# Node fusion in two column halves, up projection in two row halves, its bias on GpSimd, one expert product moved ahead of the normalisation

### Which function is being tuned?

```python
# gnn, x is the layer norm of the input, 12500 x 256
node_feat = relu(x @ W_down.T + b_down)                       # 64 wide
time_feat = relu(edge_attr @ W_time.T + b_time)               # 64 wide, by edge
node_time_feat = segment_sum(time_feat, src) / maximum(counts, 1)[:, None]
fused = relu(concatenate([node_feat, node_time_feat]) @ W_fusion.T + b_fusion)   # 64
x1 = x_input + x + fused @ W_up.T + b_up                      # 256
# ffn, y is the layer norm of x1
shared = relu(relu(y @ sW1 + sb1) @ sW2 + sb2) @ sW3 + sb3    # 256 -> 256 -> 128 -> 256
experts = relu(relu(y @ eW1 + eb1) @ eW2 + eb2) @ eW3 + eb3   # four of 256 -> 128 -> 64 -> 256
out = x1 + shared + sum_of_the_top_2_experts_by_softmax(y @ gW + gb)
```

### What does the change do?

The 64-wide fusion result of a group no longer lies in 64 partitions by up to 512 columns. Its first two tiles lie in partitions 0 to 63 and its last two in partitions 64 to 127, by 256 columns. The fusion matmul becomes two, each writing one half of the output partitions; the sum and the ReLU work on 128 by 256. The up projection keeps its four matmuls a group; each now reads 64 rows, alternately the lower and the upper, and `wu` is held twice, once in each half. The bias row is gone: GpSimd adds `b_u` to `xs` (128 by 1024) once the group before has been normed. VectorE makes the first expert product between the variance and the normalisation. The store to and load from `fused_node` follow the new layout.

```diff
--- before.py
+++ after.py
@@ -16,7 +16,7 @@
 def weight_columns(d, a, ed, sh1, sh2, e, h1, h2, out):
     k = d // P
     return {
-        "wd": (P, (k, a)), "wt": (3 * ed + 1, (3 * a,)), "wf_node": (2 * a, (2 * a,)), "wf_time": (a, (a,)), "wu": (a + 1, (d,)),
+        "wd": (P, (k, a)), "wt": (3 * ed + 1, (3 * a,)), "wf_node": (2 * a, (2 * a,)), "wf_time": (a, (a,)), "wu": (2 * a, (d,)), "b_u": (P, (d,)),
         "w1": (P, (k, sh1)), "we1": (P, (e, k, h1)), "w2": (P, (k, sh2)), "w3": (P, (out,)), "we2": (P, (e, h2)),
         "we3": (P, (e // 2, out)), "b3": (9 * (e + 1), (out,)), "b3_part": (9 * (e + 1), (3,)), "spread": (9 * (e + 1), (e // 2, P)), "wg": (P, (k, e)), "bg": (P, (e,)),
         "b_d": (2 * a, (1,)), "b_f": (2 * a, (1,)), "b_1": (P, (k,)), "b_2": (P, (1,)), "b_e1": (P, (e,)), "b_e2": (P, (e // 2,)),
@@ -80,7 +80,7 @@
     rows = [[min(P, N - (TN * g + t) * P) for t in range(nt[g])] for g in range(NG)]
 
     tables = [nc.dram_tensor(f"table{k}", (n * CH, ROW), bf16, kind="Internal").ap() for k, n in enumerate(n_ch)]
-    fused_dram = nc.dram_tensor("fused_node", (NG * A, TN * P), f32, kind="Internal").ap()
+    fused_dram = nc.dram_tensor("fused_node", (NG * P, TN * P // 2), f32, kind="Internal").ap()
     x_ln = nc.dram_tensor("x_ln", (NG * P, TN * D), f32, kind="Internal").ap()
 
     with ExitStack() as ctx:
@@ -116,7 +116,7 @@
         s_xn_a, s_xs_a, s_xt_ps, s_xt_a = sem("s_xn_a"), sem("s_xs_a"), sem("s_xt_ps"), sem("s_xt_a")
         s_down, s_nf_a, s_fuse_a, s_fused_a = sem("s_down"), sem("s_nf_a"), sem("s_fuse_a"), sem("s_fused_a")
 
-        s_minus_half, s_w5_zero, s_w5_one, s_fused_one = sem("s_minus_half"), sem("s_w5_zero"), sem("s_w5_one"), sem("s_fused_one")
+        s_minus_half, s_w5_zero, s_w5_one, s_xs_up = sem("s_minus_half"), sem("s_w5_zero"), sem("s_w5_one"), sem("s_xs_up")
         s_mean, s_ntf_ps, s_ntf_t, s_fuse_ps = sem("s_mean"), sem("s_ntf_ps"), sem("s_ntf_t"), sem("s_fuse_ps")
         s_pre, s_fused, s_up, s_x1 = sem("s_pre"), sem("s_fused"), sem("s_up"), sem("s_x1")
         s_stat, s_mv, s_var_eps, s_rs, s_xn = sem("s_stat"), sem("s_mv"), sem("s_var_eps"), sem("s_rs"), sem("s_xn")
@@ -139,7 +139,7 @@
             views[name] = v
         wd, wf_node, wf_time = views["wd"], views["wf_node"], views["wf_time"]
         wt = views["wt"]
-        wu = views["wu"]
+        wu, b_u = views["wu"], views["b_u"]
         w2, w3, wg, bg = views["w2"], views["w3"], views["wg"], views["bg"]
         we2 = views["we2"]
 
@@ -180,7 +180,7 @@
         last_load = sb("last_load", [1, 1], f32)
 
 
-        ARENA = 35136
+        ARENA = 34880
         arena = sb("arena", [P, ARENA], f32)
         top = [0]
 
@@ -278,9 +278,9 @@
         rcnt = carve([TN], f32)
         ntf = carve([TN, A], f32)
         ntf_t = carve([TN * P], f32, A)
-        fused_in = [carve([TN * P], f32, A) for _ in range(2)]
-        pre = carve([TN * P], f32, A)
-        fused = carve([TN * P], f32, A + 1)
+        fused_in = [carve([TN * P // 2], f32) for _ in range(2)]
+        pre = carve([TN * P // 2], f32)
+        fused = carve([TN * P // 2], f32)
         xs = [carve([TN, D], f32) for _ in range(2)]
         x1 = [carve([TN, D], f32) for _ in range(2)]
         xn = carve([TN, D], f32)
@@ -516,8 +516,9 @@
                     if name == "store":
                         j = a // 2
                         e.wait_ge(s_fused_a, j + 1)
+                        row = g * P + t // 2 * A
                         for i in range(2):
-                            e.dma_start(fused_dram[g * A:(g + 1) * A, (t - 1 + i) * P:(t + i) * P], fused_a[j % 2][i * A:(i + 1) * A]).then_inc(s_fused_out[j % 2], 16)
+                            e.dma_start(fused_dram[row:row + A, i * P:(i + 1) * P], fused_a[j % 2][i * A:(i + 1) * A]).then_inc(s_fused_out[j % 2], 16)
             for k, n in last_turns:
                 for m in turn_loads(k, n):
                     load_table(k, m)
@@ -528,7 +529,7 @@
                 e.dma_start(xs[g % 2][:, 0:nt[g], :].rearrange("p t d -> p (t d)"), x_ln[g * P:(g + 1) * P, 0:nt[g] * D]).then_inc(s_xln_in[g % 2], 16)
                 if g >= 2:
                     e.wait_ge(s_pre, g - 1)
-                e.dma_start(fused_in[g % 2][:, 0:nt[g] * P], fused_dram[g * A:(g + 1) * A, 0:nt[g] * P]).then_inc(s_fused_in[g % 2], 16)
+                e.dma_start(fused_in[g % 2][0:nt[g] * A // 2], fused_dram[g * P:g * P + nt[g] * A // 2, :]).then_inc(s_fused_in[g % 2], 16)
 
             def landed_x1(g):
                 return 2 * (g + 1)
@@ -739,7 +740,6 @@
                     mm = e.matmul(half(BO, t), lhs[:, t * P:(t + 1) * P], rhs, start=first and t % 2 == 0, stop=done, skip_group_check=True)
                 return mm
 
-            e.wait_ge(s_fused_one, 1)
             for i in range(NG + 1):
                 h, g = i - 1, i
                 heavy, light = i > 0, i < NG
@@ -757,7 +757,9 @@
                     layer1(h, "e1_0", lambda a, k: we1[a][:, 0, k, :])
                 if light:
                     e.wait_ge(s_ntf_t, g + 1)
-                    e.matmul(bank[BS][0:A, 0:nt[g] * P], wf_time, ntf_t[:, 0:nt[g] * P], start=True, stop=True).then_inc(s_fuse_ps, 1)
+                    for half_group in range(nt[g] // 2):
+                        mm = e.matmul(bank[BS][half_group * A:(half_group + 1) * A, 0:2 * P], wf_time, ntf_t[:, half_group * 2 * P:(half_group + 1) * 2 * P], start=True, stop=True)
+                    mm.then_inc(s_fuse_ps, 1)
                 if heavy:
                     layer1(h, "e1_1", lambda a, k: we1[a][:, 1, k, :])
                     w = nt[h] * P
@@ -770,8 +772,10 @@
                     e.wait_ge(s_fused, g + 1)
                     if g:
                         e.wait_ge(s_yt, K * g)
-                    for t in range(nt[g]):
-                        mm = e.matmul(half(BX, t), fused[:, t * P:(t + 1) * P], wu, start=True, stop=True)
+                    for q in range(2):
+                        for half_group in range(nt[g] // 2):
+                            rows_of = slice(half_group * A, (half_group + 1) * A)
+                            mm = e.matmul(half(BX, 2 * half_group + q), fused[rows_of, q * P:(q + 1) * P], wu[rows_of], start=True, stop=True)
                     mm.then_inc(s_up, 1)
                 if heavy:
                     layer1(h, "e1_2", lambda a, k: we1[a][:, 2, k, :])
@@ -1211,7 +1215,6 @@
             e.memset(w5, 0.0).then_inc(s_w5_zero, 1)
             e.wait_ge(s_w5_zero, 1)
             e.memset(w5[:, :, 0, :, E_:E_ + 1], 1.0).then_inc(s_w5_one, 1)
-            e.memset(fused[A:A + 1, :], 1.0).then_inc(s_fused_one, 1)
             mean(0)
             for i in range(NG + 1):
                 h, g = i - 1, i
@@ -1222,7 +1225,8 @@
                     e.wait_ge(s_fused_in[g % 2], 16 * (g // 2 + 1))
                     if g:
                         e.wait_ge(s_fused, g)
-                    e.tensor_tensor(pre[:, 0:w], bank[BS][0:A, 0:w], fused_in[g % 2][:, 0:w], ALU.add).then_inc(s_pre, 1)
+                    used = n * A // 2
+                    e.tensor_tensor(pre[0:used], bank[BS][0:used, 0:2 * P], fused_in[g % 2][0:used], ALU.add).then_inc(s_pre, 1)
                 if heavy:
                     n = nt[h]
                     v = lambda a, n=n: a[:, 0:n, :]
@@ -1260,7 +1264,7 @@
                     n = nt[g]
                     xq = x1[g % 2]
                     e.wait_ge(s_up, g + 1)
-                    e.wait_ge(s_xln_in[g % 2], 16 * (g // 2 + 1))
+                    e.wait_ge(s_xs_up, g + 1)
                     if g >= 2:
                         e.wait_ge(s_o, g - 1)
                     for t in range(0, n, 2):
@@ -1281,6 +1285,14 @@
                     if g:
                         e.wait_ge(s_rs, g)
                     e.tensor_scalar(var_eps[:, 0:n], mv[:, 0:n, 1], EPS, None, ALU.add).then_inc(s_var_eps, 1)
+                if heavy:
+                    w = nt[h] * P
+                    if h:
+                        e.wait_ge(s_out_ps, h)
+                    e.wait_ge(s_spread, 2 * h + 1)
+                    e.wait_ge(s_hid, hid_no(h, "e2_0"))
+                    e.tensor_tensor(e2[:, 0, 0:w], e2r[:, 0, 0:w], bank[BG][:, 0:w], ALU.mult).then_inc(s_mul, 1)
+                if light:
                     e.wait_ge(s_rs, g + 1)
                     if g:
                         e.wait_ge(s_y_ps, g)
@@ -1288,12 +1300,6 @@
                         ins = e.tensor_scalar(xn[:, t, :], xq[:, t, :], mv[:, t, 0:1], rs[:, t:t + 1], ALU.subtract, ALU.mult)
                     ins.then_inc(s_xn, 1)
                 if heavy:
-                    w = nt[h] * P
-                    if h:
-                        e.wait_ge(s_out_ps, h)
-                    e.wait_ge(s_spread, 2 * h + 1)
-                    e.wait_ge(s_hid, hid_no(h, "e2_0"))
-                    e.tensor_tensor(e2[:, 0, 0:w], e2r[:, 0, 0:w], bank[BG][:, 0:w], ALU.mult).then_inc(s_mul, 1)
                     e.wait_ge(s_spread, 2 * h + 2)
```

(14 more changed lines are left out.)

### What did one profiled run look like?

One profiled execution on the slowest core, in us unless ns is written; L12 is line 12 of the kernel. 1 busy time (PEld: TensorE's weight loads), 2 busy tenths in 40 slices (PEclk: granted clock), 3 DMA queues, 4 the chain that ended last, 5 costly groups with the idle time before them and its releaser, 6 DMA issues.

```text
span 2432.7 us, 76700 instructions
## 1 busy us (share of the span) xinstructions
PE 2205.0 (91%) x28725; PEld 1836.7 (76%) x28725; DVE 1827.4 (75%) x5482; ACT 1328.2 (55%) x2833; POOL 1172.9 (48%) x919
## 2 busy tenths in 40 slices
PE   5778877899999898999999997888789999999998
PEld 2656665788989787899999997877767666766766
DVE  9988564787889886799998886998755555656564
ACT  1667776777878677777777773000033333333343
POOL 0888887888888888887887774000000000000000
PEclk7889998999999999999999999999989999999999
DMA  2363535566666564777777775777501111111110
GB/s 73 92 172 120 143 119 152 160 182 193 201 197 205 171 189 152 211 220 221 210 223 222 220 208 172 212 204 197 169 31 40 47 51 40 39 59 39 40 47 28
DMA packets 242893, 344.93 MB, mean 142 GB/s; under 512 B 34526, under 2 KB 215444, under 8 KB 241816
## 3 DMA queue, kind: packets, MB, share of 16 engines
q1 hardware_dynamic: 199716, 228.68, 34.2%
q0 software_dynamic: 42576, 110.49, 13.6%
q10 hardware_dynamic: 234, 0.85, 0.1%
HBM read 200.62 MB, written 186.38 MB: 159 GB/s over the span
## 4 chain that ended last, share of the span: by engine, by line
PE 63%; DMA 11%; DVE 10%; issue 6%; ACT 5%; POOL 2%; DVEq 2%; SPq 0%; POOLq 0%; ACTq 0%
PE bank L639 14%; PE moved L610 11%; PE bank L726 9%; DMA table<-arena 7%; PE moved L739 7%; PE bank L596 5%; DMA arena<-table 3%; PE bank L614 3%; POOL table L1557 2%; PE bank L734 2%; ACT arena L1372 2%; PE bank L809 2%; PE moved L774 2%; DVEq L1030 2%; PE bank L767 2%
## 5 line engine op out<-in xcount | busy, mean ns | idle before, releaser
L1557 POOL DMA_INDIRECT table<-arena x832 | 1103.7, 1327 | 334.0 <-issue 275.8
L1372 ACT ACTIVATE arena<-moved 128x588 bf16<-128x588 f32 x832 | 546.4, 662 | 201.3 <-PE moved L610 114.7
L610 PE MATMUL moved<-arena 128*128 128x196 bf16 x4992 | 603.3, 258 | 13.0 <-ACT arena L1372 12.0
L610 PEld LDWEIGHTS moved<-arena 128*128 128x128 f16 x4992 | 462.3, 100 | 94.9 <-ACT arena L1372 26.9
L1366 ACT ACTIVATE arena<-bank 128x512 f32<-128x512 f32 x624 | 372.4, 597 | 155.0 <-PE bank L596 127.6
L1567 POOL TENSOR_TENSOR arena<-arena 128x4 f32<-128x4 f32 (+1 forms) x25 | 24.9, 997 | 884.5 <-DVE arena L1283 884.5
L1123 DVE TENSOR_TENSOR arena<-arena 128x3072 f16<-128x3072 f16 x208 | 364.4, 1752 | 109.8 <-PE moved L610 108.5
L1047 DVE TENSOR_TENSOR sums<-sums,bank 128x130 f32 x912 | 258.2, 283 | 143.0 <-PE bank L639 128.4
L639 PE MATMUL bank<-arena 128*128 128x65 bf16 x8208 | 314.4, 194 | 33.3 <-DVE arena L1027 14.5
L639 PE MATMUL bank<-arena,w_all 128*128 128x65 bf16 x8208 | 312.1, 194 | 21.2 <-DVE sums L1047 10.9
L639 PEld LDWEIGHTS bank<-arena 128*128 128x128 bf16 x8208 | 291.7, 98 | 40.5 <-DVE arena L1027 27.8
(11 more groups left out here) (223 smaller groups left out, 2814.6 us busy)
## 6 DMA issues: line engine op xcount, KB each, us to landing
arena<-table SPq DMA_DIRECT2D x304, 441.0 KB
arena<-in_attr SPq DMA_DIRECT2D x208, 144.0 KB
table<-arena POOLq DMA_INDIRECT x832
x_ln<-arena SPq DMA_DIRECT2D x98, 128.0 KB
arena<-in_x SPq DMA_DIRECT2D x97, 128.0 KB
arena<-x_ln SPq DMA_DIRECT2D x24, 512.0 KB, 4.8
out_rows<-arena SPq DMA_DIRECT2D x24, 512.0 KB, 3.2
fused_node<-arena SPq DMA_DIRECT2D x98, 32.0 KB
```

The lines of the kernel that those rows point to most:

```text
L610: mm = e.matmul(moved8[:, 4 * (n % 2) + h, 0:PW], slot_hot[s % NSLOT][:, t, h * P:(h + 1) * P], upper(s, 0, PW)[:, t, :], start=j == 0, st ...
L1372: e.activation(row_buf[n % NROWS], moved8[:, 4 * (n % 2):4 * (n % 2) + 3, 0:PW], ACT.Copy).then_inc(s_rows, 1)
L1557: e.indirect_dma_start(out=tables[k], out_offset=bass.IndirectOffsetOnAxis(ap=dest[s % NDEST][:, a:a + 1], axis=0), in_=row_buf[n % NROWS] ...
```

### How long did it take before?

| | |
|---|---|
| three executions | 2424.01, 2413.20, 2423.56 us, median 2423.56 us |
| the profiled execution | 2434.49 us, span 2432.7 us |
| TensorE matmul (PE) busy over the span | 2205.0 us (91%) |
| VectorE (DVE), ScalarE (ACT), GpSimd (POOL) busy | 1827.4 us (75%), 1328.2 us (55%), 1172.9 us (48%) |
| share of the chain that ended last | PE 63%, DMA 11%, DVE 10%, issue 6% |
| group loop, 2000 to 2100 us: busy in 100 us | PE 100.00, DVE 61.43, ACT 39.61, POOL 4.03; granted clock 0.98 |
| group loop, 2200 to 2300 us: busy in 100 us | PE 100.00, DVE 59.75, ACT 38.87, POOL 3.02; granted clock 0.93 |

### What was predicted before the run?

The prediction took TensorE to bound the group loop: fusion 0.5 us and up projection 1.89 to about 0.95 us save 1.4 us a turn, less about 0.2, times 25 = 30 us, giving 2394 us, range 2378 to 2414 us.

### Did it help?

Change in run time: -1.5%.

The changed kernel takes 2390.14 us (median of 4, 2387.18 to 2392.40) against 2423.78 us before (2413.20 to 2433.53); the ratio is 0.9849, with a 95% interval of 0.9824 to 0.9874, so it is about 1.5% faster (the two medians alone give 0.9861, inside the interval). The profiled execution took 2389.61 us, span 2387.8 us.

The account below looks back on a forecast made before the run.

Parts of the forecast that it names:

- TensorE sets the turn: In the loop over the 25 node groups, TensorE is busy for all 100 us of the window, so its work sets the time.
- VectorE and GpSimd don't: Group loop: VectorE busy 56.87 and GpSimd 4.03 of 100 us; GpSimd's addition falls into VectorE's idle stretch, costing nothing.
- strongest way to a slower kernel: Group loop: row halves run serially and GpSimd's addition delays VectorE's sum some 1 us a turn: about 2437 us; slower: 0.04.
- The fusion in column halves: Fusion matmul in the group loop: 1.07 us a turn; halving the columns saves about half, 0.5 us.
- The up projection in row halves: Up projection in the group loop: row halves side by side cut 1.89 us a turn to about 0.95 us.
- a share of 0.2 us for what doesn't shrink: TensorE's two split pieces: about 0.2 us a turn of fill and weight loads stays, taken off the 1.4 us saving.
- The sum of 1.2 us x 25 turns = 30 us: Whole group loop: savings of 1.4 us a turn less about 0.2 us, over 25 turns, give 30 us.

### Why was the prediction right in its time, and which of its steps were wrong?

The time was forecast at 2394 us and came out at 2390.14 us, 0.9849 of before (0.9824 to 0.9874). The main cause is that TensorE, busy in the whole group loop, has 0.8 to 0.9 us less to do in each of its turns, as two of its matmul groups now run in halves side by side; the shorter turn also met fewer falls of the granted clock. Of the 30.0 us that 22 of the loop's turns lost (all but the first and the last), 17.8 us are the shorter turn and 12.2 us the clock's falls, of which there were 15 and are 9.

1. *TensorE sets the turn; VectorE and GpSimd don't.* Right. With only the expert product moved ahead of the normalisation the kernel took 2425.33 us against 2425.93 us. GpSimd's addition of 128 by 1024 takes 2.35 us in a stretch where VectorE waits. With four of the 36 layer-one products of a turn left out of the kernel before, it took 2394.39 us, so about 0.9 us less work for TensorE at two other places of the turn is worth nearly the gain of the change. The prediction's strongest way to a slower kernel was row halves one after the other, with GpSimd's addition holding VectorE up. The kernel before with the bias moved to GpSimd and the 64 rows one after the other was indeed slower, 2432.41 us against 2425.93 us, but not by that hold-up: VectorE's normalisation still started behind a wait of 1.13 us for GpSimd's root, 1.12 us in the kernel before.

2. *The fusion in column halves saves about half of its 1.07 us, 0.5 us.* Right in mechanism, a little large: from its start to the next matmul's it went from 1.00 to 0.58 us. With each half moving all 512 columns again, that was 1.01 us, the turn 25.0 us and the time 2408.26 us.

3. *The up projection in row halves saves half of its 1.89 us, about 0.94 us, less a share of 0.2 us for what doesn't shrink.* The mechanism was right and is now shown: its eight records start in four pairs, 6 ns apart within a pair and some 215 ns from pair to pair (320 ns to the second), where the same 64-row matmuls kept in one half start one by one every 216 ns (320 ns to the second). The term was mis-sized. Side by side saves 0.85 us, but going from 65 rows to 64 costs 0.36 us of it: with only the bias moved to GpSimd, and all matmuls in the lower half, the turn grew from 25.47 to 25.85 us and the kernel to 2432.41 us, 1.0036 of before (1.0016 to 1.0057). The first weight load of the 64-row matmuls starts 0.52 us behind the start of the 128-row matmul ahead, where that of the 65-row ones starts right behind it, and the matmul behind them waits likewise. The net saving was 0.49 us. The prediction had counted nothing for the step from 65 to 64 rows. The Trainium skill, page "TensorEngine Tiling (Array Packing)", section "Key Properties", says that tiles work independently but that changing the tiling mode drains TensorE; both agree with these traces, 0.85 us won and 0.36 us paid. The whole of TensorE's saving was 0.91 us by its stretches, not the 1.2 us of the sum.

4. *The sum of 1.2 us x 25 turns = 30 us.* It came near the 33.6 us by luck, because two errors offset: the work was overstated by 0.3 us a turn, and the clock was left out. The granted clock falls from 2.4 to 1.2 GHz in some turns, just after the gate's 16 matmuls of 4 columns, and such a turn is 1.67 us longer before and 1.43 us after. How often goes with the length of the turn and not with the split: the changed kernel with four of its layer-one products done twice, so that its turn is 25.5 us, has 15 falls again and took 2424.13 us; the kernel before with four products left out, turn 24.7 us, has 9.

Left open: why a turn of 24.7 us meets the fall less often than one of 25.5 us, and whether it is the gate's matmuls that bring the fall; the runs show only the counts, each from one profiled execution, and that each fall stands right behind the gate. The profiled executions also differ ahead of the loop: it began at 1748.8 to 1752.5 us in the five traced kernels with the bias on GpSimd and at 1757.2 to 1762.1 us in the three without. But the profiled executions of these three were 4.8 to 12.9 us above the medians of their kernels, those of the five 1.0 us below to 2.5 us above. An estimate that takes this excess off the start of the loop puts all eight between 1747.7 and 1752.4 us. The loop lost 33.8 us and the timed median 33.6 us, so nothing of the gain has to lie outside the loop. The changed kernel with four products more, whose turns and falls are those of before, took 2424.13 us against 2424.39 us (ratio 0.9983, 0.9968 to 0.9998).

### What carries over to other kernels?

Where TensorE is full, price a split by the distance between starts, from the matmul ahead of it to the second one behind it, and not by its busy time: the busy times of the two groups fell from 7.5 to 4.5 us and from 13.2 to 7.9 us in seven turns, 1.19 us a turn, and the starts gave 0.91. The 64-row matmuls that write different banks ran two at a time from the two row halves here, but count a fixed loss for entering and leaving that shape among 128-row matmuls (0.36 us here): the split paid because the side-by-side part was worth more (0.85 us), and going to 64 rows without pairing was a loss. In a loop whose clock falls now and then at one spot, compare turns with and without a fall separately, and count them.

### What did the runs show of the hardware that was not expected?

- **Pairs don't need neighbours.** With both lower-half matmuls of the up projection ahead of both upper-half ones, the eight records still ran in pairs (starts 0, 14, 321, 334 ns and so on) and the kernel took 2387.25 us, as with the halves in turn. Strictly in program order the eight records could form only one pair. So, as the records read, the first matmul of the upper rows starts ahead of a lower-row one that stands before it in the program. The Trainium skill, page "TensorE: Matmul & The Clock Gate", section "Part 3: Packing small matmuls — row/col tiling", says that matmuls start and end in program order; here the measurement decides otherwise, as far as records without a mark of their rows can show it.
- **64 rows are dearer than 65.** With the same 8 records of 256 columns, one after the other in both kernels, 64 rows took 0.36 us more than 65 between 128-row neighbours (5.21 against 4.85 us, from the start of the 128-row group ahead to the transposes behind).
- **A TensorE that shows as fully busy can lose its clock.** It is busy for 100.00 us of each 100 us from 2000 to 2300 us of the kernel before, yet the granted clock falls behind a stretch of 16 matmuls that move 4 columns each, 1.8 us long, in 15 of 22 turns at a turn of 25.5 us, 13 at 25.0 us, 8 or 9 at 24.7 us and 14 at 25.85 us. Shortening the turn by 0.8 us thereby brought about 1.4 us a turn.
